# Heads in pairs of 64-row blocks of the array, later parts of queries and keys on GpSimd, and the norm applied by ScalarE

## The chip, the cores and the metric

The program runs on 1 core of one Trainium2 chip. The time is device microseconds (us) of that core; before the change the median of three runs is 969.01 us (965.54 to 971.4). PE is the matrix engine (TensorE), DVE VectorE, ACT ScalarE, POOL GpSimd, and SP the engine that issues most DMAs.

## The reference, cut to what matters

Four sequences of 512 tokens by 128 features pass through four blocks one after the other:

```python
x = L0(x)  # self-attention (masked, rotary), cross-attention to 77 tokens, MLP 128 -> 512 -> 128 (gelu)
x = L1(x)  # attention to 77 tokens (one head), router over 3 experts of width 256, gate
x = L2(x)  # cross-attention to 77 tokens
x = L3(x)  # self-attention (no mask), cross-attention to 77 tokens, MLP
def attn(q, k, v, mask):           # 16 heads of 8 features: two self, three cross
    s = einsum('bqhd,bkhd->bhqk', q, k) / sqrt(8)
    a = softmax(where(mask, s, min))
    return einsum('bhqk,bkhd->bqhd', a, v)
def ln(x): return (x - mean(x)) * rsqrt(var(x) + eps)      # ahead of each part, 8 times a sequence
```

## The kernel before

**Numbers.** The five attentions are a = 0 (self, masked), 1 and 2 (cross), 3 (self), 4 (cross). Queries and keys are split into three bf16 parts (first, rest, rest of the rest) and six products of parts are summed, so a head of 8 features becomes 48 rows of contraction (STACK holds two heads, 96 rows). The parts are written to DRAM and read back stacked (part1_out, parts_out, stack). Projections, MLPs, experts and transposes are in f32.

**Scores twice.** For each head the scores are computed twice. Steps `max` (one per 128 queries and head, 512 keys): PE computes them with the queries as weights, and VectorE takes the row maximum (with the mask added, L1283, where a = 0; without, L1286; four heads of 77 keys at once, L1288). GpSimd splits the maxima into three bf16 parts (`max_parts`, L927 to L930), PE transposes them (`max_t`, L1518, four transposes into 12 partitions), VectorE copies them out (L1297), and a DMA puts them below the stacked queries as six further rows (`max_rows`). Steps `exp`: PE computes the scores again, transposed (128 keys by 512 queries), now less the maximum through these rows (L1530, L1534), where a = 0 with the mask added by a second matmul with an identity (L1532); ScalarE applies exp (L1031). Step `pv` multiplies four such tiles with the values, in f32 and in four column blocks of 32 of the array (L1552, eight records).

**Two heads share 103 rows.** Rows 0 to 95 hold two heads, row 96 a mask row, rows 97 to 102 the maxima of both. The keys are stored once for each head of the pair, with zeros in the other head's rows, so each matmul takes 97 or 103 rows and yields one head.

**Order.** Four lanes, one for each sequence. A planner at the top of the file (class Order) merges each lane's chain of steps and its max, rows, exp and pv streams into one fixed order from costs (HOLDS, TILE_HOLDS) and weights (EAGER, URGE). Each engine runs its part of this order and waits on semaphores that count steps. PSUM has seven banks for all steps but pv, which has the eighth. `keys`, `values`, `hidden` and `gates` are buffers that one lane holds at a time. PE runs short filling matmuls (L759, L1676) where the planner expects a long gap before the first pv.

**Norm and split.** `ln_stats` (VectorE), `ln_rstd` (GpSimd, L917), `ln_norm` (VectorE, four TENSOR_SCALAR of 128x128, L1234), `ln_t` (PE and ScalarE). The split is `part1` or `proj` (ScalarE, first part), then `parts` on VectorE: the rest (L1263 or L1268), its cast (L1269) and the rest of the rest (L1270).

Of the kernel before, what the change touches and what calls it, by code (L numbers as in the profile page):

```python
# [32 lines left out]
P = 128  # L33
B, T, D = 4, 512, 128
LANES = 4
# [9 lines left out]
STACK = 2 * HD * COMBOS  # L45
MASKROW = STACK
MROW = STACK + 1
ROWS = MROW + 6
# [5 lines left out]
NSLOT = 2  # L54
# [13 lines left out]
EARLY_W = (("cols", 32), ("mod_b", NMOD), ("e_b2", E), ("ident", P), ("tail", 2), ("w_rt", 3 * E), ("w_qkv0", 3 * D),  # L68
# [14 lines left out]
    "mods": ("pe", "dve"), "mask_q": ("dve",), "keys_init": ("act",),  # L83
# [5 lines left out]
    "ln_stats": ("dve",), "ln_rstd": ("pool",), "ln_norm": ("dve",), "ln_t": ("pe", "act"),  # L89
    "rope": ("pe", "dve"), "proj": ("pe", "act"), "v": ("pe", "act"),  # L90
    "part1": ("act",), "parts": ("dve",), "part1_out": ("sp",), "parts_out": ("sp",), "stack": ("sp",),
# [11 lines left out]
def tiles(a):  # L103
    return 16 if a in SELF else 4
# [87 lines left out]
def tables():  # L192


    return of(1, ("mods", 0), ("mods", 1), ("mask_q",), ("keys_init", 0), ("keys_init", 1), ("keys_init", 2), *[("mask_t", kb) for kb in range(TB)], ("bias_rows",), ("anchors_",),
              ("e2_t", 0), ("e2_t", 1), ("e2_out", 0), ("e2_out", 1), ("e2_out", 2)) + [("give", "gates")]


def sequence(s):
# [10 lines left out]
HOLDS = {"mods": (4.15, 1.5), "mask_q": (1.8,), "keys_init": (3.2,), "mask_t": (.43, .43), "bias_rows": (4., .56), "anchors_": (7., .4), "e2_t": (.6, .6), "e2_out": (1., .7),  # L210
         "ln_stats": (1.45,), "ln_rstd": (1.05,), "ln_norm": (1.07,), "ctx_stats": (2.,), "ln_t": (.44, .7),
         "ctx_norm": (2.5,), "rope": (.86, .82), "part1": (.56,), "parts": (1.85,), "v": (.89, .6), "ctx_t": (.25, .7),
         "ctx_k": (.8, .8), "gate_cols": (.3,), "ctx_v": (.88, 1.9), "gates": (.4, .5), "ctx_split": (1.62,), "max_parts": (1.1,),
         "max_t": (.32, .33), "pv": (1.03,), "pv_out": (.5,), "heads_t": (.44, .8), "attn_t": (.44, .5), "attn_out": (.89, .65),
# [5 lines left out]
TILE = {("max", 0): (.22, .655), ("max", 3): (.22, .605), ("exp", 0): (.44, .495)}  # L220
TILE_HOLDS = {"max": (.135, .385), "exp": (.22, .49)}
LANDED = {"load": 2.5, "store": 2.2, "part1_out": 2.4, "parts_out": 2.4, "stack": ((4.3, 4.6), (3.,) * HG), "ctx_out": 2.7, "ctx_stack": 2.5, "max_rows": 1.9}
# [3 lines left out]
BANKS, MAX_BANKS, EXP_BANKS, PV_BANKS = 7, 3, 3, 1  # L226
WARM, WARM_FIRST = .22, 24
TABLE_LOAD, TABLE_KEPT = 1.3, -155.5521
RUN_OF = {("mlp_h", 0): True, ("mlp_h", FC - 1): False, ("gate_h", None): True, ("expert_h", 2 * E - 1): False}
EAGER = {"chain": 0.402302, "rows": 0.079655, "max": 0.045613, "exp": 0.067963, "pv": -0.094917, "tables": 0.167988}  # L230
URGE = ((1.48002, 0.56757, -0.01121, -0.28919, 0.53438, 0.18988, -0.51151, -1.49688),
# [3 lines left out]
CLOSING, CORE_PHASE = ("attn_out", "mlp_add", "l1_add"), {0: 0, 1: 1, 2: 4, 3: 5, 4: 6}  # L235
FAIR, CAP = 0.0018983, 75.05742


class Order:
# [4 lines left out]
    def __init__(self):  # L244
# [7 lines left out]
        self.fill = {}  # L252
# [5 lines left out]
    def before(self, item):  # L258
# [7 lines left out]
        if kind == "max":  # L266
            a, hg, t = rest
            first = [me("sp", "stack", a, 0, hg // 2)] + ([me("sp", "stack", a, 1, hg)] if a in SELF else [me("sp", "ctx_stack", CL[a])] + ([me("pool", "bias", 2)] if a == 2 else []))
            second = []
            if len(self.maxima) >= MAX_BANKS:  # L270
                first.append(("dve", self.maxima[-MAX_BANKS]))
            if t == 0 and len(self.rows[lane]) >= 2:
                second.append(("pool", self.rows[lane][-2]))
            return first, second
        if kind == "exp":
            a, hg, t = rest
            first, second = [me("sp", "max_rows", a, hg), ("dve", (1, "e2_out", 2)), ("dve", (1, "mask_t", TB - 1))], []
            if len(self.exps) >= EXP_BANKS:
                first.append(("act", self.exps[-EXP_BANKS]))
            if hg % 2 == 0 and t == 0:  # L280
# [6 lines left out]
            if t % 4 == 0 and len(self.groups) >= NSLOT:  # L287
                second.append(("pe", self.groups[-NSLOT]))
            return first, second
        if kind == "pv":  # L290
            a, hg, kb = rest
            first = [me("act", "exp", a, hg, 4 * kb + 3), me("act", "v", a) if a in SELF else me("act", "ctx_v")]
            return first, []
        if kind == "pv_out":
            return [me("pe", "pv", rest[0], 2 * rest[1] + 1, tiles(rest[0]) // 4 - 1)], []
        if kind == "max_parts":
            return [me("dve", "max", *rest, tiles(rest[0]) - 1)], []
# [6 lines left out]
        if kind == "ln_t":  # L304
            return [me("dve", "ln_norm", *rest), ("dve", (1, "mods", 0 if rest[0] < 4 else 1))], []
        if kind == "ctx_t":
            return [me("pool", "ctx_norm"), ("dve", (1, "mods", 1))], []
        if kind == "ctx_stats":
            return [me("sp", "load"), ("act", (1, "keys_init", 2))], []
# [6 lines left out]
        if kind in ("mask_t", "anchors_"):  # L316
            return [("dve", (1, "mask_q"))], []
        if kind == "rope":
# [11 lines left out]
        if kind == "ctx_stack":  # L330
            return [me("sp", "ctx_out")] + ([me("pe", "exp", {1: 1, 2: 2}[rest[0]], HG - 1, 3)] if rest[0] else []), []
# [9 lines left out]
        if kind == "stack":  # L341
            a, w = rest[:2]
            return [me("sp", "parts_out", a, w), ("act", (1, "keys_init", 1))], []
        if kind == "bias":
            return [me("dve", "ln_norm", QKIN_LN[rest[0]])] + ([me("dve", "gates", 1)] if rest[0] == 3 else []) + ([me("pe", "exp", 1, HG - 1, 3)] if rest[0] == 2 else []), []
# [1400 lines left out]
```

## Time and profile before

| what | value |
|---|---|
| median of 3 runs | 969.01 us |
| span of the profiled execution | 968.4 us, 15733 instructions |
| busy PE / DVE / ACT / POOL | 96% / 73% / 57% / 15% |
| DMA | 57.50 MB, mean 59 GB/s |
| mean granted PE clock | 0.970 |

The profiled execution's own time is not listed beside its span; the span of 968.4 us lies 0.6 us below the median of the runs. Busy time is the union of an engine's instructions; the end of a matmul is modelled, so distances from start to start tell more of PE than lengths. An idle time is put down to what ended it.

### The profile page before, as it was taken

Reading aid. Unit: us, or ns where it says so; the run is one execution under the profiler, and the core shown is the slowest. Engines: PE = TensorE matmul, PEld = TensorE weight load, DVE = VectorE, ACT = ScalarE, POOL = GpSimd, SP = SyncE. Lnnn points to the kernel's source line nnn. Section 1 sums busy time; section 2 is a strip of 40 time slices with the busy share of each in tenths; the row PEclk is TensorE's granted clock in tenths of the full one; section 3 lists DMA queues with packets and bytes.
Section 4 is the critical chain, followed back from the end, with each engine's and each line's share of the span. In section 5 each row is a group of like instructions: output and inputs, shape, how many; then the busy total and the mean of one; then the engine's idle time right before and its main releaser. Section 6 shows DMA issues by size and latency. Waiting matters only on the chain.

```text
span 968.4 us, 15733 instructions
## 1 busy us (share of the span) xinstructions
PE 927.7 (96%) x5130; PEld 417.1 (43%) x5130; DVE 704.5 (73%) x1933; ACT 550.0 (57%) x1033; POOL 146.9 (15%) x388
## 2 busy tenths in 40 slices
PE   8979999999999999999999998999999999999998
PEld 8833533434334344444444544334333434324443
DVE  5688888879888757644454666899699998885742
ACT  5014554654656657684437362377576776686573
POOL 1022002002010012210111120022001112022210
PEclk7878999999999999999999998999999999999999
DMA  8040322013120113000020234012422141004301
GB/s 314 33 114 25 79 68 74 21 43 103 37 83 18 50 33 105 3 8 1 1 67 6 67 91 112 7 47 89 104 73 63 38 116 25 2 19 121 80 3 33
DMA packets 66324, 57.50 MB, mean 59 GB/s; under 512 B 19407, under 2 KB 63427, under 8 KB 65988
## 3 DMA queue, kind: packets, MB, share of 16 engines
q1 hardware_dynamic: 64996, 54.73, 19.9%
q10 hardware_dynamic: 1248, 1.77, 0.5%
q8 instruction: 42, 0.69, 0.3%
q14 instruction: 38, 0.31, 0.1%
HBM read 31.01 MB, written 24.49 MB: 57 GB/s over the span
## 4 chain that ended last, share of the span: by engine, by line
PE 83%; DVE 9%; issue 3%; ACT 2%; DMA 1%; POOL 0%; SPq 0%; ACTq 0%; DVEq 0%; POOLq 0%
PE pv_bank L1552 16%; PE bank L1530 11%; PE bank L1507 11%; PE bank L1532 6%; PE bank L1534 4%; PE bank L1663 3%; PE bank L1658 3%; PE bank L1611 3%; PE bank L1510 3%; PE bank L1612 3%; PE bank L1645 2%; PE bank L1577 2%; PE bank L1518 2%; DVE mx L1286 2%; PE bank L1480 2%
## 5 line engine op out<-in xcount | busy, mean ns | idle before, releaser
L1031 ACT ACTIVATE pr<-bank 128x512 f32<-128x512 f32 (+1 forms) x704 | 371.1, 601 | 150.0 <-PE bank L1532 98.4
L1283 DVE CUSTOM_DVE_ANT_0 bank<-bank,mask_q 128x512 f32<-128x512 f32 x256 | 170.7, 714 | 30.9 <-PE bank L1507 29.3
L1286 DVE TENSOR_REDUCE mx<-bank 128x1 f32<-128x512 f32 x256 | 161.3, 681 | 29.6 <-PE bank L1507 28.8
L1530 PE MATMUL bank<-qs,ks 103*128 103x512 bf16 x512 | 177.5, 385 | 3.5 <-DMA qs<-mrow 2.8
L1507 PE MATMUL bank<-ks,qs 97*128 97x512 bf16 x512 | 165.8, 394 | 8.2 <-issue 7.8
L1552 PE MATMUL pv_bank<-pr,va 128*32 128x512 f32 x1024 | 136.7, 607 | 0.2
L1532 PE MATMUL bank<-mask_k,identb 128*128 128x512 bf16 x256 | 98.4, 384 | 0.0
L1288 DVE TENSOR_REDUCE mx<-bank 128x4 f32<-128x308 f32 x192 | 81.2, 469 | 19.5 <-PE bank L1510 18.9
L1530 PEld LDWEIGHTS bank<-qs,ks 103*128 103x128 bf16 x512 | 46.3, 98 | 113.5 <-ACT pr L1031 37.4
L1507 PEld LDWEIGHTS bank<-ks,qs 97*128 97x128 bf16 x512 | 47.1, 99 | 98.7 <-issue 27.5
L927 POOL CAST mp<-mx 128x16 bf16<-128x16 f32 x80 | 16.4, 205 | 476.6 <-DVE mx L1283 176.1
L917 POOL TENSOR_TENSOR rstd<-var,eps_pow 128x4 f32<-128x4 f32 x32 | 33.8, 1055 | 280.2 <-DVE var L1226 257.0
L1534 PE MATMUL bank<-qs,ksc 103*77 103x512 bf16 x192 | 61.1, 387 | 2.2 <-DMA qs<-mrow 2.0
L1297 DVE COPY mrow<-bank 12x512 bf16<-12x512 bf16 x80 | 33.0, 413 | 36.7 <-PE bank L1518 34.2
L1552 PE MATMUL pv_bank<-pr,vac 128*32 128x512 f32 x384 | 50.6, 603 | 1.3 <-ACT pr L1031 1.3
L1311 DVE TENSOR_TENSOR x<-x,bank 128x512 f32<-128x512 f32 x28 | 19.1, 686 | 44.3 <-PE bank L1577 25.7
L1035 ACT ACTIVATE u<-pv_bank 128x512 f32<-128x512 f32 x40 | 23.9, 596 | 40.8 <-PE pv_bank L1552 40.6
L1066 ACT ACTIVATE hid<-bank,anchors 128x512 f32<-128x512 f32 x24 | 16.5, 687 | 52.2 <-PE bank L1612 52.2
L1510 PE MATMUL bank<-ksc,qs 97*128 97x154 bf16 x384 | 43.4, 234 | 0.5 <-DVE mx L1286 0.5
L1234 DVE TENSOR_SCALAR xn<-x,mv,rstd 128x128 f32<-128x128 f32 x128 | 39.1, 375 | 6.5 <-POOL rstd L917 6.4
L1510 PEld LDWEIGHTS bank<-ksc,qs 97*128 97x128 bf16 x384 | 29.8, 99 | 30.8 <-issue 11.3
L1552 PEld LDWEIGHTS pv_bank<-pr,va 128*32 128x32 f32 x1024 | 20.3, 108 | 47.8 <-ACT pr L1031 30.5
(223 smaller groups left out, 1228.1 us busy)
## 6 DMA issues: line engine op xcount, KB each, us to landing
qs<-q_parts SPq DMA_DIRECT2D x40, 384.0 KB, 4.7
q_parts<-xn SPq DMA_DIRECT2D x20, 384.0 KB, 2.6
ks<-k_parts SPq DMA_DIRECT2D x64, 96.0 KB, 2.3
q_parts<-xn SPq DMA_DIRECT2D x20, 256.0 KB, 2.2
k_parts<-u SPq DMA_DIRECT2D x8, 384.0 KB, 2.4
q_parts<-u SPq DMA_DIRECT2D x20, 128.0 KB, 2.1
qs<-mrow SPq DMA_DIRECT2D x160, 6.0 KB
late<-late_w SPq DMA_DIRECT2D x1, 2432.0 KB, 14.5
```

The costliest lines, as they stand in the source:

```text
L917: pool.tensor_tensor(rstd[s][:, :], var[s][:, :], eps_pow[:, 0:1].to_broadcast([P, TB]), ALU.pow).then_inc(pool_done, 1)
L1031: act.activation(pr[0:K, 4 * (group % NSLOT) + t % 4, :], bank(k)[0:K, :], ACT.Exp, scale=SCALE).then_inc(act_done, 1)
L1234: ins = dve.tensor_scalar(xn[s][:, t, :], x[s][:, t, :], mv[s][:, t, 0:1], rstd[s][:, t:t + 1], ALU.subtract, ALU.mult)
L1283: dve.tensor_tensor_reduce(b[:, :], b[:, :], mask_q[:, qb, :], 1.0, -3e38, ALU.add, ALU.max, dst[:, qb, g, e:e + 1]).then_inc(dve_done, 1)
L1286: dve.tensor_reduce(dst[:, qb, g, e:e + 1], b[:, :], AX.X, ALU.max).then_inc(dve_done, 1)
L1288: dve.tensor_reduce(dst[:, t, :, :].rearrange("p g e -> p (g e)"), b[:, 0:4 * NK].rearrange("p (h n) -> p h n", h=4), AX.X, ALU.max).then_ ...
L1507: ins = pe.matmul(b[:, :], qs[s][0:R, g, qb * P:(qb + 1) * P], ks[s][0:R, e, g, :], start=True, stop=True)
L1510: ins = pe.matmul(b[:, g * 2 * NK:(g + 1) * 2 * NK], qs[s][0:R, 2 * hg + g, t * P:(t + 1) * P], ksc[s][0:R, 2 * hg + g, :, :].rearrange("p ...
L1530: ins = pe.matmul(b[:, :], ks[s][0:ROWS, e, g, kb * P:(kb + 1) * P], qs[s][0:ROWS, g, :], start=True, stop=(a != 0))
L1532: ins = pe.matmul(b[:, :], identb[:, :], mask_k[:, kb, :], start=False, stop=True)
L1534: ins = pe.matmul(b[0:NK, :], ksc[s][0:ROWS, g, e, :], qs[s][0:ROWS, g, :], start=True, stop=True)
L1552: ins = pe.matmul(b[32 * j:32 * j + 32, :], w, pr[:, n + j, :], start=(hg % 2 == 0 and kb == 0), stop=(hg % 2 == 1 and kb == last), skip_g ...
```

## The change

A head now has 64 rows of the array: row 0 the mask row, 1 to 48 the products, 49 to 51 its maxima. The second head of a pair lies at rows 64 to 115. Keys are stored once. A step of `max` or `exp` is a pair of heads in two neighbouring PSUM banks, one matmul for each half of the array, one reduction or one exp over both. Where a = 0 the exp step has eight matmuls of 64 rows by 64 columns, four scores and four masks; mask_s is mask_k with its halves exchanged, made by two DMAs (`mask_swap`). `max_t` is one transpose into 72 columns. On GpSimd come the second and third part of the split, and the negative mean times rstd; ScalarE applies the norm. The constant rows come by DMAs of the start (18 on ScalarE's queue, 2 later on SP's) instead of two ScalarE steps (`keys_init`, L955 and L959) and GpSimd memsets (L753, L909). The stacked queries come in two DMAs instead of one. exp tiles have three slots instead of two. The planner's costs and weights are new, it puts a price on a change of the array's shape (SWITCH, SAME), and so the order is another throughout.

```diff
-STACK = 2 * HD * COMBOS
-MASKROW = STACK
-MROW = STACK + 1
-ROWS = MROW + 6
+HALF = P // 2
+SROW = 1
+STACK = HD * COMBOS
+MROW = SROW + STACK
+ROWS = MROW + 3
-NSLOT = 2
+NSLOT = 3
+MAXW, MAXROWS, MAXCOLS = 16, 48, 72
-BANKS, MAX_BANKS, EXP_BANKS, PV_BANKS = 7, 3, 3, 1
+BANKS, MAX_PAIRS, EXP_PAIRS, PV_BANKS = 7, 2, 2, 1
+ROW_MODES = {"pv": 1, "max": 2, "exp": 2, "weigh": 4}
+SWITCH = .1
...
 # start, ScalarE's queue
+for e in range(2):
+    act.dma_start(ks[0][HALF * e:HALF * e + SROW, :, :], ...).then_inc(loaded_rows, 16)
+    act.dma_start(ks[0][HALF * e + MROW:HALF * e + ROWS, :, :], ...).then_inc(loaded_rows, 16)
+for s in range(LANES - 1):
+    ones_row(act, s, loaded_rows)                       # two DMAs
+for s in range(LANES):
+    for e in range(2):
+        act.dma_start(ksc[s][HALF * e + MROW:HALF * e + ROWS, :, :], ...).then_inc(loaded_rows, 16)
 act.wait_ge(loaded_cond, 16)
 act.activation(cond[:, 1, :], cond[:, 0, :], ACT.Silu).then_inc(set_act, 1)
...
 # GpSimd
 def ln_rstd(k, s, m):
-    pool.tensor_tensor(rstd[s], var[s], eps_pow..., ALU.pow).then_inc(pool_done, 1)
+    pool.tensor_tensor(rstd[s], var[s], eps_pow..., ALU.pow)
+    link(pool, pool_link, n, pool.tensor_scalar(nm[s], mv[s][:, :, 0], -1.0, None, ALU.mult))
+    pool.tensor_tensor(nmr[s], nm[s], rstd[s], ALU.mult).then_inc(pool_done, 1)
+def parts(k, s, a, w):
+    pool.wait_ge(dve_done, count("dve", k))
+    part, rest = [qpart(w, s, c) for c in range(3)], r1[w][s][:, :]
+    link(pool, pool_link, n, pool.tensor_copy(part[1], rest))
+    pool.tensor_tensor(part[2], rest, part[1], ALU.subtract).then_inc(pool_done, 1)
...
 # ScalarE
+def ln_norm(k, s, m):
+    act.wait_ge(pool_done, count("pool", (s, "ln_rstd", m)))
+    for t in range(TB):
+        ins = act.activation(xn[s][:, t, :], x[s][:, t, :], ACT.Identity, scale=rstd[s][:, t:t + 1], bias=nmr[s][:, t:t + 1])
 def exp(k, s, a, hg, p):
-    act.activation(pr[0:K, 4 * (group % NSLOT) + t % 4, :], bank(k)[0:K, :], ACT.Exp, scale=SCALE)
+    act.activation(pr[0:K, at:at + 2, :], pair(k)[0:K, :, :], ACT.Exp, scale=SCALE)
...
 # VectorE
-def ln_norm(k, s, m): ...
 def max(k, s, a, hg, p):
+    if a == 0:
+        for e in range(2):
+            ins = dve.tensor_tensor_reduce(b[:, e, :], b[:, e, :], mask_q[:, qb, :], ..., dst[:, e, g, qb:qb + 1])
+    elif a in SELF:
+        dve.tensor_reduce(dst[:, :, g, qb], b[:, :, :], AX.X, ALU.max)
...
 # TensorE
 def max(k, s, a, hg, p):
     if a in SELF:
-        ins = pe.matmul(b[:, :], qs[s][0:R, g, qb * P:(qb + 1) * P], ks[s][0:R, e, g, :], start=True, stop=True)
+        for e in range(2):
+            r = HALF * e
+            ins = pe.matmul(b[:, e, :], qs[s][r:r + MROW, g, qb * P:(qb + 1) * P], ks[s][r:r + MROW, g, :], start=True, stop=True)
 def exp(k, s, a, hg, p):
+    if a == 0:
+        for e in range(2):
+            r = HALF * e
+            for c in range(2):
+                pe.matmul(b[HALF * c:HALF * (c + 1), e, :], ks[s][r:r + ROWS, g, kb * P + HALF * c:kb * P + HALF * (c + 1)], qs[s][r:r + ROWS, g, :], start=True, stop=False)
+        for e in range(2):
+            r = HALF * e
+            for c in range(2):
+                m = mask_k if c == e else mask_s
+                ins = pe.matmul(b[HALF * c:HALF * (c + 1), e, :], identb[r:r + HALF, r:r + HALF], m[r:r + HALF, kb, :], start=False, stop=True)
+    else:
+        for e in range(2):
+            r = HALF * e
+            ... # one matmul of ROWS rows for each half (77 or 128 keys by 512 queries)
```

## Rows read from the trace of the kernel before

**Rows 1.** The page: span, and busy time of each engine.
```profile
span 968.4 us, 15733 instructions
PE 927.7 (96%) x5130; PEld 417.1 (43%) x5130; DVE 704.5 (73%) x1933; ACT 550.0 (57%) x1033; POOL 146.9 (15%) x388
```
**Rows 2.** The page: granted PE clock in 40 slices, in tenths.
```profile
PEclk7878999999999999999999998999999999999999
```
**Rows 3.** The page: the chain that ended last, by engine.
```profile
PE 83%; DVE 9%; issue 3%; ACT 2%; DMA 1%; POOL 0%; SPq 0%; ACTq 0%; DVEq 0%; POOLq 0%
```
**Rows 4.** Groups by line and shape, PE: busy us, mean ns, idle before.
```profile
L1530 PE MATMUL bank<-qs,ks 103*128 103x512 bf16 x512 | 177.5, 385 | 3.5 <-DMA qs<-mrow 2.8 <-DVE mx L1283 0.7
L1507 PE MATMUL bank<-ks,qs 97*128 97x512 bf16 x512 | 165.8, 394 | 8.2 <-issue 7.8
L1532 PE MATMUL bank<-mask_k,identb 128*128 128x512 bf16 x256 | 98.4, 384 | 0.0
L1534 PE MATMUL bank<-qs,ksc 103*77 103x512 bf16 x192 | 61.1, 387 | 2.2 <-DMA qs<-mrow 2.0 <-ACT pr L1031 0.2
L1510 PE MATMUL bank<-ksc,qs 97*128 97x154 bf16 x384 | 43.4, 234 | 0.5 <-DVE mx L1286 0.5
L1518 PE MATMUL bank<-identb,mp 128*12 128x128 bf16 x320 | 31.5, 222 | 3.0 <-POOL mp L930 3.0
```
**Rows 5.** PE's timeline from 200 us: start, length, instruction.
```profile
200.82 0.82 PE L1507 MATMUL bank<-ks,qs 97*128 97x512 bf16 x3
201.57 1.06 PE L1552 MATMUL pv_bank<-pr,va 128*32 128x512 f32 x8
202.57 0.39 PE L1507 MATMUL bank<-ks,qs 97*128 97x512 bf16 x1
202.79 1.02 PE L1472 MATMUL bank<-xt,early 128*128 128x512 f32 x2
203.65 0.38 PE L1530 MATMUL bank<-qs,ks 103*128 103x512 bf16 x1
203.87 0.38 PE L1532 MATMUL bank<-mask_k,identb 128*128 128x512 bf16 x1
```
**Rows 6.** Groups by line and shape, VectorE.
```profile
L1286 DVE TENSOR_REDUCE mx<-bank 128x1 f32<-128x512 f32 x256 | 161.3, 681 | 29.6 <-PE bank L1507 28.8
L1234 DVE TENSOR_SCALAR xn<-x,mv,rstd 128x128 f32<-128x128 f32 x128 | 39.1, 375 | 6.5 <-POOL rstd L917 6.4
L1297 DVE COPY mrow<-bank 12x512 bf16<-12x512 bf16 x80 | 33.0, 413 | 36.7 <-PE bank L1518 34.2 <-DMA qs<-mrow 1.5
L1270 DVE TENSOR_TENSOR u<-hid,xn 128x512 bf16<-128x512 f32 x20 | 14.8, 740 | 0.7
L1269 DVE CAST xn<-hid 128x512 bf16<-128x512 f32 x20 | 9.1, 453 | 0.7
```
**Rows 7.** Stages: busy us of PE, PEld, DVE, ACT, POOL; clock, DMA, GB/s.
```profile
700.00:800.00 100.00, 98.71 (x590) 35.87 (x586) 92.85 (x189) 69.63 (x133) 13.84 (x41) 1.00 0.26 70
sum 800.00, PE 780.29 PEld 331.30 DVE 599.39 ACT 479.26 POOL 118.80; mean PE 97.54 PEld 41.41 DVE 74.92 ACT 59.91 POOL 14.85
```
**Rows 8.** Groups by line and shape, ScalarE.
```profile
L1031 ACT ACTIVATE pr<-bank 128x512 f32<-128x512 f32 x512 | 271.6, 602 | 137.2 <-PE bank L1532 98.4 <-PE bank L1530 37.3
L967 ACT ACTIVATE pg<-bank,affine 128x77 f32<-128x77 f32 x4 | 1.7, 423 | 0.0
```
**Rows 9.** Groups by line and shape, GpSimd.
```profile
L917 POOL TENSOR_TENSOR rstd<-var,eps_pow 128x4 f32<-128x4 f32 x32 | 33.8, 1055 | 280.2 <-DVE var L1226 257.0 <-PE bank L1507 13.6 <-PE bank L1510 6.5
L942 POOL TENSOR_TENSOR x<-x,bias_b 128x512 f32<-128x512 f32 x8 | 10.7, 1346 | 0.3
```
**Rows 10.** Timeline from 866 us, VectorE and GpSimd.
```profile
865.70 4.02 DVE L1234 TENSOR_SCALAR xn<-x,mv,rstd 128x128 f32<-128x128 f32 x7
866.62 2.50 POOL L942 TENSOR_TENSOR x<-x,bias_b 128x512 f32<-128x512 f32 x2
```
**Rows 11.** The last DMA issue on ScalarE's queue at the start.
```profile
3.53 0.48 ACTq L747 DMA_DIRECT2D qs<-mask_SxS_bk  x1
```

More of the change, by code:

```diff
@@ L101, with pairs @@
 }
-def tiles(a):
-    return 16 if a in SELF else 4
+def pairs(a):
+    return 8 if a in SELF else 2
 def of(s, *steps):
@@ L251, in __init__, with mode_of, turn @@
         self.pv_banks, self.pv_bank, self.pv_after = [None] * PV_BANKS, {}, {}
-        self.fill = {}
+        self.fill, self.mode = {}, 0
+    def mode_of(self, item):
+        return 3 if item[1:3] == ("exp", 0) else ROW_MODES.get(item[1], 0)
+    def turn(self, item):
+        return SWITCH if STEPS[item[1]][0] == "pe" and self.mode_of(item) != self.mode else 0.
     def holds(self, item):
@@ L266, in before @@
         if kind == "max":
-            a, hg, t = rest
+            a, hg, p = rest
             first = [me("sp", "stack", a, 0, hg // 2)] + ([me("sp", "stack", a, 1, hg)] if a in SELF else [me("sp", "ctx_stack", CL[a])] + ([me("pool", "bias", 2)] if a == 2 else []))
             second = []
-            if len(self.maxima) >= MAX_BANKS:
-                first.append(("dve", self.maxima[-MAX_BANKS]))
-            if t == 0 and len(self.rows[lane]) >= 2:
+            if len(self.maxima) >= MAX_PAIRS:
+                first.append(("dve", self.maxima[-MAX_PAIRS]))
+            if p == 0 and len(self.rows[lane]) >= 2:
                 second.append(("pool", self.rows[lane][-2]))
@@ L275, in before @@
         if kind == "exp":
[L276 to L280, printed above, removed]
+            a, hg, p = rest
+            first, second = [me("sp", "max_rows", a, hg), ("dve", (1, "e2_out", 2)), ("sp", (1, "mask_swap"))], []
+            if len(self.exps) >= EXP_PAIRS:
+                first.append(("act", self.exps[-EXP_PAIRS]))
+            if hg % 2 == 0 and p == 0:
                 free = [self.known([dep] if dep else []) for dep in self.pv_banks]
@@ L286, in before @@
                 second.append(me("act", "v", a))
-            if t % 4 == 0 and len(self.groups) >= NSLOT:
+            if p % 2 == 0 and len(self.groups) >= NSLOT:
                 second.append(("pe", self.groups[-NSLOT]))
@@ L395, in start, with bank_times @@
         if freed_by(item):
-            free = [self.known([dep] if dep else []) for dep in self.banks]
-            free = [when for when in free if when is not None]
-            if not free:
+            free = self.bank_times(item)
+            if min(free) >= NEVER:
                 return None
             at = max(at, min(free))
-        return max(at, self.free[STEPS[item[1]][0]]), later
+        return max(at, self.free[STEPS[item[1]][0]] + self.turn(item)), later
+    def bank_times(self, item):
+        free = [0. if not dep else NEVER if dep not in self.end else self.known([dep]) for dep in self.banks]
+        return [max(pair) for pair in zip(free, free[1:])] if item[1] in ("max", "exp") else free
     def run(self, item):
@@ L411, in run @@
         if freed_by(item):
-            n = self.first_free(self.banks)
-            self.bank[item], self.bank_after[item] = n, self.banks[n]
-            self.banks[n] = freed_by(item)
+            free = self.bank_times(item)
+            n = free.index(min(free))
+            taken = range(n, n + 2 if kind in ("max", "exp") else n + 1)
+            self.bank[item], self.bank_after[item] = n, [self.banks[i] for i in taken if self.banks[i]]
+            for i in taken:
+                self.banks[i] = freed_by(item)
+        if STEPS[kind][0] == "pe":
+            self.mode = self.mode_of(item)
         for n, (engine, hold) in enumerate(zip(STEPS[kind], self.holds(item))):
@@ L499, in merge @@
                 del self.taken["values"]
-            if item[1] == "exp" and item[2] in SELF and item[4] == tiles(item[2]) - 1:
+            if item[1] == "exp" and item[2] in SELF and item[4] == pairs(item[2]) - 1:
                 del self.taken[f"keys{item[3]}"]
@@ L693, in build @@
         rt_row = scratch[0:1, sw + 3 * P:sw + 3 * P + E]
-        banks = [ps(f"bank{n}", [P, T]) for n in range(BANKS)]
+        bank_all = ps("bank", [P, BANKS, T])
+        banks = [bank_all[:, n, :] for n in range(BANKS)]
         pv_banks = [ps(f"pv_bank{n}", [P, T]) for n in range(PV_BANKS)]
@@ L769, in _ @@
                 dve.memset(eps_pow[:, :], -0.5)
+                for s in range(LANES):
+                    dve.memset(mp[s][:, :, MAXROWS:MAXCOLS], 0.0)
                 do(dve.memset(va[0][:, :, :, :, :], 0.0))
@@ L800, in free_bank, with pair @@
             def free_bank(pe, step):
-                if BANK_AFTER[step]:
-                    engine, freed = BANK_AFTER[step]
+                for engine, freed in dict.fromkeys(BANK_AFTER[step]):
                     pe.wait_ge(done[engine], count(engine, freed))
                 return banks[BANK[step]]
+            def pair(step):
+                return bank_all[:, BANK[step]:BANK[step] + 2, :]
             def bank(step):
```

302 lines of the change are left out of this document (154 added, 148 removed), and 6 rows, old and new, of the table URGE.

## The prediction

> **What bounds the kernel now.** Read the page first: PE is busy for 927.7 of 968.4 us, VectorE for 704.5, ScalarE for 550.0, GpSimd for 146.9 [rows 1]. The chain of waits runs over PE for 83% of the span and over VectorE for 9% [rows 3], so it is PE's own queue that sets the end, and what the change takes off PE counts until another engine is level with it. PE is idle for 40.7 us (968.4 less 927.7). Its clock is granted in full nearly throughout [rows 2]. Next, the groups by line tell what PE does: 512 + 512 + 256 + 192 score matmuls of 512 columns, 384 of 154 columns, 320 short transposes [rows 4]. Their mean lengths of 385 to 394 ns contain the way through the array; what one costs in a stream is read from starts in PE's timeline: 203.65 to 203.87, that is 0.22 us [rows 5]. Last, the stages: over 100 to 900 us PE is busy for 780.3 of 800 us and VectorE for 599.4, but from 700 to 800 us VectorE has 92.9 beside PE's 98.7 [rows 7]. There the second engine stands close behind.
>
> The profiled span of 968.4 us lies 0.6 us under the median of the runs, so I sum against the span and take the sum as the time.
>
> **Score matmuls in halves.** If two matmuls in different row halves run at once, a pair costs one slot of 0.22 us [rows 5]. Maxima of self-attention: 512 slots become 256, 256 x 0.22 = 56 us less. Exp of a = 0: 256 scores and 256 masks take 512 slots; the 128 new steps have eight matmuls, four at a time in the quarters of the array, so two slots each, 256 slots, 56 us less. Exp of a = 3: 256 slots become 128, 28 us less. Exp of the cross-attentions: 192 become 96, 21 us less. Sum 161 us. The trace shows no matmuls in row halves. The nearest row is pv, whose records lie four side by side in column blocks: eight records take 1.00 us from 201.57 to 202.57, and two records of an f32 matmul on the whole array, with as many columns each, 0.86 us (202.79 to 203.65) [rows 5]. So blocks of the array do run at once, four abreast, and I take rows to do as columns. The bounds: 161 us less if fully at once; if one after the other, the slots of 128, 96 and 256 pairs stay as they are and the masked exp steps go from four slots to eight, 128 x 4 x 0.22 = 113 us more.
>
> Maxima of the cross-attentions: 384 matmuls of 154 columns become 768 of 77, as many columns. They cost 43.4 us now [rows 4]; side by side they would cost half, 22 less; if each of the 768 cost what one of 154 does, 43 more. I take 0, between the ends, since as many weight loads again stand against half the columns.
>
> Transposes of the maxima: 320 become 80. With 128 columns against 512 in 0.22 us, one is 0.055, so 240 fewer are 13 us; by busy time (31.5/320 = 0.098 [rows 4]) 24. I take 13.
>
> **Changes of the array's shape.** Three maxima in a row and then pv take 0.75 us from 200.82 to 201.57, 0.66 of it in slots, so the change into pv costs 0.09; pv's 1.00 less 0.86 puts 0.14 on the way out [rows 5]. Call it 0.1 each. There are now 176 pv steps and 80 transposes into 12 columns (320/4 [rows 4]) in a shape of their own, at most 512 changes. After, the transposes are in the common shape, but the maxima and exps are not, the masked exps have yet another, and 704 steps of them lie among projections and pv. Reading the present order with its 5130 records [rows 1] and its pairs joined, about 930 changes come out instead of some 490. An order that knows the price needs fewer. I take 300 more, 30 us, with ends at 0 and 44.
> By the Trainium skill, TensorEngine Tiling, Key Properties, a change of tiling mode drains the array. The row agrees that it costs. If a drain were the whole way through the array, 0.385 less 0.22 = 0.16 us [rows 4, 5] for each of 440 changes, 70 us would stand in place of 30 and the sum would be 869.
>
> **PE's sum.** 927.7 - 161 - 13 + 30 = 784 us.
>
> **VectorE.** Off it go the norm, 39.1 us; the cast and the last difference of 28 splits, 28 x (0.453 + 0.740) = 33 us; and most of the copy of the maxima, 128 columns for 512: 80 x 0.413 = 33 us now, 16 less, between 0 and 25 [rows 6]. Where a reduction runs over both heads, 128 take the place of 256 of 681 ns; between nothing and half of 174 us is saved. Start-up of an instruction is what it saves, 0.1 each: 13. Together 101, which leaves 603, 77% of PE's 784. From 700 to 800 us, PE loses about 25 and gains 4, down to 78, and VectorE loses 13, down to 80: level. Two level engines need not wait much, since today's 92.9 beside 98.7 [rows 7] do not.
>
> **ScalarE.** The norm is 128 instructions with a scale and a bias for each partition. The nearest row, 77 columns with both, has 423 ns [rows 8]: 54 us at most, pipelined perhaps 40. In exchange 352 exps over 1024 columns replace 704 of 602 ns: between nothing and half of them less. The two initializing steps go. ScalarE has room (57%), so no price; but a norm now waits behind exps in its queue.
>
> **GpSimd.** 28 x 2 instructions of 512 columns: the nearest has two inputs and 1346 ns [rows 9], so 75 us at most, and two further small ones behind each of 32 rstd of 1055 ns. 147 becomes at most 240 us, a quarter of the span. Behind each split stand other lanes' rstd and maxima, which then start up to 2.7 us late.
> One cost goes with it. Seven norm instructions on VectorE take 4.02 us beside two GpSimd additions of 2.50 us, where 375 ns each would be 2.6 [rows 6, 10]. By the Trainium skill, Advanced Engine Details and Errata, VectorE Performance Modes, the second SBUF port of VectorE is shared with GpSimd and they block each other; the row agrees. The rule speaks against 75 us more of GpSimd, but the norm and the split, which it would strike, leave VectorE; by the rule the 16 additions left over from rotary steps would lose 16 x 1.3 = 21 us of an engine with room, by the row as much.
>
> **Latency.** Each norm gets two small GpSimd steps and four slower instructions, about 1 us, eight times a sequence; each split about 1.5 us, seven times. These 18 us of a lane lie beside three other lanes' work, except at the two ends: three or four such steps at the start, one at the end.
>
> **The start.** 18 DMA issues stand ahead of the Silu on ScalarE's queue, which PE's first real work waits for; one issue takes 0.48 us [rows 11]: 9 us, of which some lie under the loads that the Silu's readers wait for. Between 0 and 9, and 2 back from ScalarE's initializing and GpSimd's fills; I take 5. On SP's queue mask_swap's two issues (1 us) stand behind the last mask transpose and ahead of nothing that is due before the first exp.
>
> **Sum.** PE 784, idle as now 41, start 5: 830 us.
>
> **Rivals.**
> *A better mix* (795). With less PE work per score step, VectorE's steps could be spread so that the stages are even, and shape changes stay at today's number: 784 - 30 + 41 = 795. For it: over the whole span VectorE has 77% of PE. Against it: one order, written out in advance, with two pairs of banks instead of three banks for maxima and as many for exps, seven in all.
> *Waits take PE's place* (885). Lanes of 18 us more latency, GpSimd's later splits, ScalarE's later norms, a bank pair held for two heads' reductions (1.3 us). If PE's idle time goes from 41 to what a busy share of 88% leaves, 784/0.88 = 891, less some of the changes of shape in those gaps: 885. For it: 700 to 800 us, where VectorE would stand at the 80 that PE has. Against it: today 92.9 and 98.7 share the same 100 us.
> *The halves run one after the other* (about 1100, slower). Place: each pair of score matmuls. Price: none of the 161 is gained, and the masked exps take 113 more: 968 + 113 - 13 + 30 + 5 = 1103. It decides from the point where under half of the overlap comes: 161 f = 113 (1 - f) + 22 gives f = 0.49. Against it: pv's column blocks [rows 5]; for it: no row shows two row blocks at once.
>
> **How the numbers follow.** The forecast has a chance of 0.60, own range 805 to 865; the better mix 0.16; waits 0.18; halves in a row 0.05; the last 0.01 is for no change. Predicted 830. The range of 780 to 895 takes in the first three with their bounds and leaves out about 0.15. A change of under 0.5% (5 us) can't be told from none by a few runs. Faster: 0.94, same: 0.01, slower: 0.05.
>
> **What would show it.** The two matmuls of a pair start within a few hundredths of a us of each other, and pairs follow each other at 0.22; a masked exp step takes 0.44. PE's busy time near 780, VectorE's near 600, GpSimd's near 230. The norm's instructions stand under ScalarE at 0.3 to 0.45. If PE's share falls below 90% and the chain of waits shows VectorE or ScalarE for a third of the span, waits took over. If pairs follow at 0.44, the forecast is wrong from its first term.

## The result and the profile after

The changed kernel takes 932.27 us (median of 4 runs, 931.22 to 938.73); beside it the kernel before took 970.02 (965.54 to 971.4). The ratio is 0.9641, 95% interval 0.96 to 0.9683. Faster, as predicted, but 102 us short of the forecast of 830 and outside its range of 780 to 895.

The page of the changed kernel, with the lines that answer to [rows 1] and [rows 2]: span, busy time of each engine, granted PE clock in 40 slices; then the shares of the chain of waits, as in [rows 3].

```profile
span 931.5 us, 16298 instructions
...
PE 820.4 (88%) x5762; PEld 332.7 (36%) x5762; DVE 601.1 (65%) x1533; ACT 558.5 (60%) x800; POOL 191.6 (21%) x508
...
PEclk7888997897999999989997999986999999998999
...
PE 64%; DVE 13%; ACT 10%; issue 5%; DMA 4%; SPq 2%; POOL 1%; ACTq 0%; DVEq 0%; POOLq 0%
```

Three sums can be made from such a page. Idle is the span less PE's busy time. The clock loss is the span times what the mean granted clock lacks to 1: the clock has two levels, 1.2 and 2.4 GHz, so a matmul at the lower one takes twice as long. PE's work is its busy time less that loss. Before: idle 40.7, loss 968.4 x (1 - 0.970) = 29, work 899. After, with a mean granted clock of 0.929: idle 111, loss 66, work 754. So PE's work fell by 144 us, and 107 of these came back as idle time and low clock. The sums count low clock in idle time as loss too: by the trace's clock records PE was busy for 53 of 58 us at the lower clock before, and for 114 of 132 us after. With the loss inside its busy time alone (27 and 57 us) the work is 901 and 763, a fall of 138.

The pairs themselves do what the change says. PE's timeline of the changed kernel (start, length, line, tiles, records joined), beside [rows 5]:

```profile
126.28 0.38 PE L1564 MATMUL bank<-ks,qs 49*128 49x512 bf16 x2
126.59 1.06 PE L1621 MATMUL pv_bank<-pr,va 128*32 128x512 f32 x8
127.58 0.41 PE L1591 MATMUL bank<-qs,ks 52*64 52x512 bf16 x4
...
299.98 0.41 PE L1591 MATMUL bank<-qs,ks 52*64 52x512 bf16 x4
300.23 0.38 PE L1596 MATMUL bank<-mask_k,identb 64*64 64x512 bf16 x1
300.23 0.38 PE L1596 MATMUL bank<-mask_s,identb 64*64 64x512 bf16 x2
300.23 0.38 PE L1596 MATMUL bank<-mask_k,identb 64*64 64x512 bf16 x1
300.44 0.38 PE L1591 MATMUL bank<-qs,ks 52*64 52x512 bf16 x4
300.66 0.38 PE L1596 MATMUL bank<-mask_k,identb 64*64 64x512 bf16 x1
300.67 0.38 PE L1596 MATMUL bank<-mask_s,identb 64*64 64x512 bf16 x2
```

Both halves of a pair of maxima (the first line) lie within the 0.38 us of one matmul. Four scores start together at 299.98, four masks at 300.23, the next four scores at 300.44 and their masks at 300.66: a masked step takes 0.43 to 0.46 us. The groups by line that answer to [rows 4], [rows 8] and [rows 9] (busy time in all, mean ns of one, then idle time before and its releasers):

```profile
L1339 DVE TENSOR_REDUCE mx<-bank 128x2 f32<-128x1024 f32 x128 | 152.8, 1220 | 36.5 <-PE bank L1564 35.9
...
L1564 PE MATMUL bank<-ks,qs 49*128 49x512 bf16 x512 | 96.3, 402 | 18.0 <-DVE mx L1336 6.9 <-issue 5.5 <-DMA ks<-k_parts 2.1
...
L1060 ACT ACTIVATE xn<-x,nmr,rstd 128x128 f32<-128x128 f32 x128 | 52.6, 487 | 24.5 <-POOL nmr L974 24.5
...
L1570 PE MATMUL bank<-ksc,qs 49*128 49x77 bf16 x768 | 30.5, 213 | 5.4 <-DMA qs<-q_parts 3.0 <-ACT pr L1096 1.1 <-DVE mx L1341 0.5
...
L994 POOL TENSOR_TENSOR u<-hid,xn 128x512 bf16<-128x512 f32 x20 | 23.1, 1157 | 1.6
...
L1576 PE MATMUL bank<-identb,mp 128*72 128x128 bf16 x80 | 19.9, 248 | 5.0 <-POOL mp L988 2.3 <-DVE xn L1360 1.5 <-ACT pr L1096 0.8
...
L993 POOL CAST xn<-hid 128x512 bf16<-128x512 f32 x20 | 12.2, 611 | 109.3 <-DVE hid L1324 84.4 <-DVE hid L1319 24.9
```

Where PE waits is told by its waits (line, what it waited for, us in all, times, longest):

```profile
PE bank L1591 <- DMA qs<-mrow: 8.4, 6, 2.5
PE bank L1629 <- ACT u L1100: 7.3, 15, 0.8
PE bank L1564 <- DVE mx L1336: 6.9, 11, 0.9
PE bank L1603 <- ACT pr L1096: 5.6, 12, 0.8
...
PE bank L1601 <- DMA qs<-mrow: 5.2, 2, 4.7
PE bank L1601 <- ACT pr L1096: 5.0, 15, 0.6
```

Many pauses, behind VectorE, ScalarE and the DMAs alike: PE's records leave 229 gaps, before 76. All but 15 are under 1 us; these 15 add up to 35 us of the 111. The longest stands behind a row of maxima. The chain of waits from 608 us (start, length, what):

```profile
608.96 0.32 PE bank L1564 x2
609.28 1.02 PE pv_bank L1621 x8
610.30 0.03 issue
610.33 0.38 SPq L931
610.71 0.04 issue
610.75 0.43 SPq L931
611.18 0.04 issue
611.23 0.72 SPq L937
611.95 0.04 issue
611.99 4.53 DMA qs<-mrow
616.52 0.05 issue
616.57 0.61 PE bank L1601
```

SP's queue sends keys (L931) ahead of a row of maxima (L937), and the row takes 4.53 us to land. PE's next step in the written order needs that row, so PE stands from 611.9 to 616.57.

By stretches of 100 us ([rows 7]; columns PE, PEld, DVE, ACT, POOL, granted clock, DMA share, GB/s) the loss stands in the stages of self-attention, where the pairs were to bring most; the stretch from 300 us, with little of it, is beside them for comparison:

```profile
100.00:200.00 100.00, 87.32 (x726) 27.18 (x726) 83.35 (x260) 55.54 (x81) 18.25 (x40) 0.90 0.23 61
...
300.00:400.00 100.00, 93.89 (x775) 36.73 (x774) 53.85 (x163) 69.13 (x102) 19.65 (x61) 1.00 0.12 33
...
600.00:700.00 100.00, 80.97 (x597) 29.60 (x597) 76.89 (x119) 57.44 (x75) 31.37 (x82) 0.86 0.35 83
700.00:800.00 100.00, 87.60 (x659) 27.71 (x652) 73.63 (x112) 76.01 (x93) 18.34 (x52) 0.98 0.23 60
```

No engine is full there: from 600 to 700 us PE has 81 us at a clock of 0.86 and VectorE 77. From the first to the last exp, the first self-attention of the four lanes took 77 to 353 us before and 73 to 371 after, the second 630 to 877 and 587 to 846: 276 and 247 us, now 298 and 259.

### The profile page after: what moved, and what is told of

It is laid out like the page before. It is cut to its first block, busy times and chain, and to the rows that moved or that the text cites. A ratio compares the mean times of both kernels' runs of the same rounds, so it can differ in the third digit from the quotient of the medians.

```text
span 931.5 us, 16298 instructions
## 1 busy us (share of the span) xinstructions
PE 820.4 (88%) x5762; PEld 332.7 (36%) x5762; DVE 601.1 (65%) x1533; ACT 558.5 (60%) x800; POOL 191.6 (21%) x508
## 4 chain that ended last, share of the span: by engine, by line
PE 64%; DVE 13%; ACT 10%; issue 5%; DMA 4%; SPq 2%; POOL 1%; ACTq 0%; DVEq 0%; POOLq 0%
PE pv_bank L1621 14%; ACT pr L1096 6%; DVE bank L1336 5%; PE bank L1564 5%; PE bank L1591 4%; PE bank L1601 4%; PE bank L1727 3%; PE bank L1732 3%; DVE mx L1339 3%; PE bank L1680 3%; DMA qs<-mrow 3%; PE bank L1681 3%; PE bank L1596 3%; PE bank L1714 2%; PE bank L1646 2%
## 5 line engine op out<-in xcount | busy, mean ns | idle before, releaser
L1096 ACT ACTIVATE pr<-bank 128x1024 f32<-128x1024 f32 (+1 forms) x352 | 340.5, 1023 | 121.4 <-PE bank L1596 70.7
L1339 DVE TENSOR_REDUCE mx<-bank 128x2 f32<-128x1024 f32 x128 | 152.8, 1220 | 36.5 <-PE bank L1564 35.9
L1564 PE MATMUL bank<-ks,qs 49*128 49x512 bf16 x512 | 96.3, 402 | 18.0 <-DVE mx L1336 6.9
L1341 DVE TENSOR_REDUCE mx<-bank 128x8 f32<-128x616 f32 x96 | 73.8, 794 | 46.6 <-PE bank L1570 42.7
L1591 PE MATMUL bank<-qs,ks 52*64 52x512 bf16 x512 | 57.0, 435 | 13.2 <-DMA qs<-mrow 8.4
L1060 ACT ACTIVATE xn<-x,nmr,rstd 128x128 f32<-128x128 f32 x128 | 52.6, 487 | 24.5 <-POOL nmr L974 24.5
L1601 PE MATMUL bank<-qs,ks 52*128 52x512 bf16 x256 | 51.9, 425 | 11.7 <-DMA qs<-mrow 5.2
L1596 PE MATMUL bank<-mask_k,identb 64*64 64x512 bf16 x256 | 55.5, 423 | 0.0
L1596 PE MATMUL bank<-mask_s,identb 64*64 64x512 bf16 x256 | 54.5, 423 | 0.0
L1603 PE MATMUL bank<-qs,ksc 52*77 52x512 bf16 x192 | 36.5, 406 | 12.7 <-ACT pr L1096 5.6
```

Of the source, the lines that this page charges most:

```text
L1060: ins = act.activation(xn[s][:, t, :], x[s][:, t, :], ACT.Identity, scale=rstd[s][:, t:t + 1], bias=nmr[s][:, t:t + 1])
L1096: act.activation(pr[0:K, at:at + 2, :], pair(k)[0:K, :, :], ACT.Exp, scale=SCALE).then_inc(act_done, 1)
L1339: dve.tensor_reduce(dst[:, :, g, qb], b[:, :, :], AX.X, ALU.max).then_inc(dve_done, 1)
L1341: dve.tensor_reduce(dst[:, :, :, 2 * p:2 * p + 2], b[:, :, 0:4 * NK].rearrange("p e (g t n) -> p e g t n", g=2, t=2), AX.X, ALU.max).then_ ...
L1564: ins = pe.matmul(b[:, e, :], qs[s][r:r + MROW, g, qb * P:(qb + 1) * P], ks[s][r:r + MROW, g, :], start=True, stop=True)
L1591: pe.matmul(b[HALF * c:HALF * (c + 1), e, :], ks[s][r:r + ROWS, g, kb * P + HALF * c:kb * P + HALF * (c + 1)], qs[s][r:r + ROWS, g, :], st ...
```

## The experiments

All are compared with the kernel before beside them (966.6 to 970.0 us). Idle, loss and work of PE are worked out from each page as above.

| kernel | us | ratio, 95% interval | idle | loss | work | DVE / ACT busy |
|---|---|---|---|---|---|---|
| before | 970.0 | 1 | 41 | 29 | 899 | 705 / 550 |
| after | 932.3 | 0.9641 (0.96 to 0.9683) | 111 | 66 | 754 | 601 / 559 |
| norm_dve | 961.9 | 0.9935 (0.9907 to 0.9963) | 120 | 88 | 752 | 637 / 510 |
| parts_dve | 950.5 | 0.9819 (0.9782 to 0.9857) | 117 | 84 | 754 | 632 / 560 |
| both_dve | 978.1 | 1.0105 (1.0051 to 1.0159) | 134 | 95 | 750 | 668 / 511 |
| before_np | 1024.5 | 1.0585 (1.0554 to 1.0616) | 80 | 45 | 897 | 648 / 599 |
| fillers | 938.5 | 0.9686 (0.9664 to 0.9708) | 58 | 20 | 861 | 603 / 559 |
| dve_half | 920.2 | 0.949 (0.9443 to 0.9536) | 105 | 65 | 752 | 475 / 557 |
| act_half | 914.2 | 0.9453 (0.9421 to 0.9486) | 106 | 53 | 754 | 600 / 419 |
| pe_half | 927.7 | 0.9595 (0.9564 to 0.9625) | 124 | 77 | 728 | 601 / 557 |
| all_half | 863.2 | 0.8928 (0.8897 to 0.896) | 97 | 56 | 713 | 475 / 417 |
| no_rows | 909.9 | 0.9428 (0.9386 to 0.947) | 97 | 51 | 760 | 601 / 558 |
| before_order | 925.1 | 0.9591 (0.9539 to 0.9643) | 29 | 18 | 874 | 706 / 567 |
| after_order | 850.1 | 0.879 (0.8763 to 0.8818) | 62 | 39 | 745 | 601 / 571 |
| pairs_order | 866.4 | 0.8959 (0.8929 to 0.8989) | 74 | 48 | 745 | 663 / 527 |
| np_order | 926.5 | 0.959 (0.9548 to 0.9632) | 34 | 23 | 873 | 639 / 613 |

### The change taken apart, in the orders as they were

norm_dve: the norm back on VectorE.

```diff
-ins = act.activation(xn[s][:, t, :], x[s][:, t, :], ACT.Identity, scale=rstd..., bias=nmr...)
+ins = dve.tensor_scalar(xn[s][:, t, :], x[s][:, t, :], mv..., rstd..., ALU.subtract, ALU.mult)
```

> The changed kernel with the norm back on VectorE (and GpSimd's two small steps gone), the order of all engines otherwise as in the changed kernel. Theory A (the new places of norm and split make the lanes late; PE waits for them): most of the 70 us of added PE idle time shrinks, 932 becomes 900 to 915, PE idle under 85. Theory B (PE waits in its fixed order for evictions, maxima rows and exps; norm's place does not matter): 925 to 940, PE idle 95 to 115. Theory V (VectorE is the bound of the self-attention stages): 39 us come back to it, so slower, 940 to 965.

parts_dve: the split's later parts back on VectorE.

```diff
-link(pool, pool_link, n, pool.tensor_copy(part[1], rest))
-pool.tensor_tensor(part[2], rest, part[1], ALU.subtract)
+do(dve.tensor_copy(parts3[1], rest))
+dve.tensor_tensor(parts3[2], rest, parts3[1], ALU.subtract)
```

> The changed kernel with the second and third part of the split back on VectorE, the order otherwise as in the changed kernel. Theory A: 900 to 920, since each of 28 splits is done some 0.7 us earlier and GpSimd's maxima start earlier. Theory B: 925 to 940. Theory V: 33 us more on VectorE, slower, 940 to 960.

both_dve: both edits at once, so the pairs alone (with all else that came with them: the constant rows by DMA, the third slot of exp tiles, the new order; no run takes these apart).

> The changed kernel with the norm and the later parts of the split both back on VectorE: the pairs of heads alone, in the changed kernel's order. Each alone cost 30 and 18 us. Theory E: VectorE is at 670 us, and the two add up or more: 970 to 1000, slower than the kernel before though its PE work is 144 us shorter. Theory P: the second costs little beside the first: 955 to 970. Theory S: ScalarE has its 53 us back, 925 to 950.

before_np: the two edits the other way round, in the kernel before: only the norm and the split move.

> The kernel before with only the norm on ScalarE and the split's later parts on GpSimd, in its own order; score matmuls over full rows. PE-bound as before: if PE alone sets the end, 960 to 972 (no gain). Theory A: later lanes make it slower, 975 to 1000. Theory V: VectorE loses 72 us and was close behind PE in the stages from 600 to 800, so faster, 945 to 960.

Each move back costs, 30 and 18 us, and both together 46: inside the ranges that theory V and, for both, theory E gave. So in this order it isn't these moves that the changed kernel suffers from. But the pairs alone in this order are slower than the kernel before (978), and the moves alone in the old order cost 56 us (1024, outside every expectation). PE's work is 750 to 754 us in all four forms with pairs and 897 to 899 in both without: only idle time and clock loss move. Taken apart within a fixed order, both parts of a change that gains look like losses. Something else, which fits the parts to each other, is in play.

### Is it the clock?

fillers: 2658 short matmuls of 128 columns in 180 places where the changed kernel's PE paused (the expectation counts a pair in the two halves as one, 1678).

```diff
+if step in FILLERS:
+    b = free_bank(pe, step)
+    for _ in range(FILLERS[step]):
+        ... # matmuls of identb into the step's own bank, ahead of the step
```

> The changed kernel with 1678 short extra matmuls (pairs of 128 columns in halves for max and exp, 128 columns on the whole array elsewhere; results overwritten) ahead of the 180 steps at which PE waited over 0.1 us, so that PE works while it waits. Theory C (the low clock costs 37 us more than before because PE pauses): low-clock time falls from 134 us to under 80, the time to 900 to 920. If the clock follows the halved array use, not the pauses: low-clock time stays near 134 and the time at 930 to 950.

The granted clock of the changed kernel and of this one:

```profile
die 0 (median of its cores): 931.5 us, clock 0.929
```

```profile
die 0 (median of its cores): 938.3 us, clock 0.979
```

With the pauses filled the clock stays up, though the score matmuls still use halves of the array: the low clock follows the pauses. Some of the fillers take the whole array, but after_order, below, has the same halves and no fillers, and points the same way: 111 pauses of over 0.05 us for 211, and 77 us at 1.2 GHz for 132. The time did not fall to 900 to 920 but rose by 6 us. The fillers add 107 us to PE's work, more than the 53 us of idle time that they take up, so what the clock alone costs is not settled by this run.

### Which engine holds the order up?

dve_half: maxima of self-attention over columns 256 to 511 alone.

```diff
-dve.tensor_reduce(dst[:, :, g, qb], b[:, :, :], AX.X, ALU.max)
+dve.tensor_reduce(dst[:, :, g, qb], b[:, :, T // 2:T], AX.X, ALU.max)
```

> The changed kernel, its order kept; the mask's addition with its maximum and the row maxima of the self-attentions read columns 256 to 511 alone (the scale of the exp is a thousandth, so that nothing overflows). Left out: half the columns of these maxima. That takes about 137 us off VectorE (96 x 0.25 + 128 x 0.6 + some) and makes each eviction of a bank of scores up to 0.6 us shorter; PE's and ScalarE's work stay. Theory E (PE's pauses are waits for the evictions of score banks and what follows them): PE's idle time falls from 110 to under 70 and the time to 860 to 895. Theory P (PE's own work and its clock set the time): 920 to 940. Theory S (ScalarE's exps are what the stages wait for): 915 to 935, with the VectorE pauses replaced by waits for ScalarE.

act_half: each exp over half the columns.

```diff
-act.activation(pr[0:K, at:at + 2, :], pair(k)[0:K, :, :], ACT.Exp, scale=SCALE)
+act.activation(pr[0:K, at:at + 2, T // 2:T], pair(k)[0:K, :, T // 2:T], ACT.Exp, scale=SCALE)
```

> The changed kernel, its order kept; each exp of two heads runs over columns 256 to 511 of both alone (512 elements for 1024). Left out: the exp of the other columns, whose places hold ones. About 352 x 0.43 = 150 us off ScalarE, each step of exps up to 0.43 us shorter. Theory E (VectorE's evictions): 905 to 930, PE's waits for the exp banks gone (25 us) and the others left. Theory P: 920 to 940. Theory S: 860 to 895.

pe_half: products with the values over half the columns for the middle key blocks.

```diff
-ins = pe.matmul(b[32 * j:32 * j + 32, :], w, pr[:, n + j, :],
+cs = slice(0, T if kb == last or (kb == 0 and hg % 2 == 0) else T // 2)
+ins = pe.matmul(b[32 * j:32 * j + 32, cs], w, pr[:, n + j, cs],
```

> The changed kernel, its order kept; the products of probabilities and values of the middle key blocks run over 256 columns for 512. Left out: half the columns of these products. About 34 us off PE, nothing off the others. Theory P: 895 to 905, the time falls by all of it. Theory E and theory S: 922 to 935, since PE only waits longer, and the granted clock falls further (under 0.92).

all_half: all three.

> The changed kernel, its order kept, with the three reductions at once: maxima over half the columns (137 us off VectorE), exps over half the columns (150 us off ScalarE), products of the middle key blocks over half the columns (34 us off PE); the scale of the exp a thousandth. Left out: those columns. Alone they brought 12, 18 and 4 us. Theory O (PE's pauses come from the order in which the steps are written out and from the way that a result takes from engine to engine, whichever engine is slow): the gains only add up or a little more, 885 to 900, and PE stays idle for 90 us or more. Theory M (engines cover each other: where one is made faster the next one is late): all three at once bring much more than their sum, 800 to 860, with PE idle for under 70 us.

no_rows: the rows of maxima are not sent; the diff takes the DMA of `max_rows` and the waits for it away, and the rows hold a constant.

> The changed kernel, its order kept; the rows of maxima are not sent into the queries any more (their place holds a constant from the start), so that no exp waits for the maxima of its heads; maxima, their split, transpose and copy are still made. Left out: the subtraction of the maxima, and 80 DMAs; the scale of the exp is a thousandth. Theory R (the row's way from the maxima to the scores, DMA landing included, holds PE: 25 us of idle time are put down to it): 870 to 905. Theory O (in the written order another wait comes next): 912 to 930, the pauses at these places taken over by waits for score banks.

No single engine: 127 us less of VectorE bring 12 us, 139 less of ScalarE 18, 26 less of PE's work 5. Theories E, S and P each had an engine whose own run was to show 860 to 905, and none did: all three fall as the whole cause. All three reductions together bring 69, twice their sum of 35 (41 of the 69 are PE's work): they cover for each other, as theory M had it, though PE still idles 97 us, as theory O had it; 863 lies between the ranges of the two. Without the rows the kernel gains 22 us, idle time and clock loss together 30; the 910 lies between the ranges of theories R and O. The rows' way is a cause, but of a fifth of the 102 us that the forecast missed.

### The order itself

Then the steps were left as they are and their order changed. One thing goes with the order: the planner's own filling matmuls, which it sets where it expects a long gap. The list of steps is a string, one letter a step, in place of the choice by weights; it was found by moving single steps to and fro under the planner's durations. The same edit was made for the kernel before, for the pairs alone (as both_dve) and for the moves alone (as before_np), each with an order sought for its own steps.

```diff
-            for lane, stream in enumerate(streams):
-                ... # the stream whose head has the lowest key by EAGER, URGE, OWN, SAME
+            if written:
+                n = ord(written.pop(0)) - ord("a")
+                best = 0., streams[n % 4 if n < 20 else 0][("chain", "rows", "max", "exp", "pv", "tables")[n // 4]]
```

> The changed kernel with the same steps and instructions, in another order: the list of steps is written out as a string, found by moving single steps to and fro under the planner's own durations (those of the norm, the split and the scale and bias step taken from the trace). Nothing is left out. PE's own work should stay at 757 us. Theory O (the pauses come from the order in which the steps stand): idle and low clock fall to half or less, 757 + 55 + 35 = 847, between 825 and 875. Theory W (the pauses belong to the ways between the engines, which any order has): 915 to 940.

> The kernel before with the same steps and instructions in an order found in the same way. Nothing is left out. PE's work of 901 us stays. Theory O: idle 37 and clock loss 30 fall to some 15 and 20: 930 to 945. Theory W: 955 to 975.

> The pairs of heads alone (norm and later parts of the split on VectorE, as before), in an order found in the same way for these steps. Nothing is left out. In the changed kernel's order this took 978 us. Theory O: 845 to 890, so most of the gain is the pairs'; the moves off VectorE are worth the difference to the changed kernel in its own new order, 5 to 30 us. Theory W: 950 or more.

> The kernel before with only the norm on ScalarE and the later parts of the split on GpSimd, in an order found in the same way for these steps. Nothing is left out. In its old order this took 1024 us. Theory O: 930 to 950, no gain over the kernel before in its new order, since PE's work of 901 us stays the bound. Theory W: 1000 or more.

The pages of after_order (with its first waits of PE) and of before_order:

```profile
span 846.2 us, 16148 instructions
...
PE 784.1 (93%) x5690; PEld 319.5 (38%) x5690; DVE 601.2 (71%) x1533; ACT 570.9 (67%) x808; POOL 191.2 (23%) x508
...
PEclk7767999999999999999999999999999999999999
...
PE 70%; DVE 6%; ACT 3%; issue 3%; DMA 2%; SPq 2%; POOL 0%; DVEq 0%; ACTq 0%; POOLq 0%
```

```profile
PE bank L1568 <- issue: 7.4, 3, 3.2
PE bank L1440 <- PEq L845: 4.5, 1, 4.5
PE bank L1568 <- DVE mx L1340: 4.1, 7, 0.7
PE bank L1607 <- DMA qs<-mrow: 3.5, 4, 1.5
...
PE bank L1595 <- DMA qs<-mrow: 2.9, 2, 1.8
```

```profile
span 921.0 us, 15517 instructions
...
PE 891.9 (97%) x5004; PEld 405.2 (44%) x5034; DVE 705.6 (77%) x1933; ACT 567.3 (62%) x1039; POOL 144.9 (16%) x388
...
PEclk7799999999999999999999999999999999999999
```

The same steps take 850 us in another order, 82 less than in their own; the waits for rows are 1.8 us at most, where one had 4.7, and after the first four slices no slice has a clock below nine tenths. VectorE's busy time is the same to 0.1 us; ScalarE's is 12 us longer, 10 of it for eight more loads of its function tables (ACT_TABLE_LOAD). Idle time and clock loss fall from 177 to 101 us, somewhat less than the half that theory O named. Its ranges of time held for the pairs' two kernels; the two without pairs came out 5 and 4 us below them. Theory W falls in all four kernels: the order is a cause of the pauses.

The filling matmuls of the kernel before and of the changed one, beyond those of the start that all have:

```profile
L1676 PE MATMUL pv_bank<-ones 128*128 128x128 f32 x96 | 13.8, 315 | 0.0
```

```profile
L1745 PE MATMUL pv_bank<-ones 128*128 128x128 f32 x72 | 10.7, 317 | 0.0
```

In after_order and before_order none are left, in pairs_order 8 and in np_order 22. So the expectations' "nothing is left out" doesn't hold for them, and up to 11 of the 82 us can be theirs. They account for the 9 us by which PE's work fell in after_order, and for 14 of the 25 in before_order. Another 7 there can be records that its trace lacks: it has 5004 matmuls beside 5034 weight loads, and 30 at 0.22 us are 7. In np_order the fillers are 8 of 24 us; the rest is not explained.

The order is not the whole cause. It was worth 45 us to the kernel before as well (970 to 925). With orders sought alike, PE's work falls by 129 us from before_order to after_order (874 to 745) and the time by 75 (925.1 to 850.1): idle time and clock loss still rise by 54, from 47 to 101, where they rose by 107 in the planner's orders. So about half of what came back belongs to the order; no run tells what the other half belongs to. Two things stand in every order of the pairs and no run takes them apart: two pairs of banks each for maxima and exps instead of three single banks, and PE steps that are shorter while the ways from engine to engine need not be.

Of the 75 us the pairs alone bring 59 (866.4), the moves off VectorE 16 more beside the pairs, and nothing without them (926.5 against 925.1, though VectorE has 67 us less). Nothing shows that these orders are the best ones, so a few us between two of them may be the search's.

## Why the prediction failed

- **PE's sum: right within 6 us, in part by luck.** 161 off the scores, 13 off the transposes and 30 on for changes of shape make 144; PE's work fell by 144, or by 138 with the loss inside its busy time alone. Pairs start together, the masked step takes 0.43 to 0.46 us for the 0.44 of the text, and the rival of halves in a row falls with this. But two amounts lie in that agreement and pull apart. The maxima of the cross-attentions, put at 0, fell by 13 us, from 43.4 [rows 4] to 30.5. And at each pause the last matmul counts with its whole way through the array, some 0.39 us for a slot of 0.22 [rows 4, 5]; with 211 pauses of over 0.05 us for 57 before, that is an estimated 26 us more of busy time.
- **The changes of shape: right.** From the pair of maxima at 126.28 to pv at 126.59 it takes 0.31 us for a slot of 0.22, and from there to the scores at 127.58 it takes 0.99 for the 0.86 of the text: 0.09 on the way in, 0.13 on the way out. Counted by the shapes of the matmuls in the traces, there are about 760 changes for 470 before (leaving out matmuls of four rows or columns and fewer), 290 more for the 300 of the text. The dearer case of 0.16 us would make these 46 us, 16 more than the sum has; the starts speak against it. By the Trainium skill, TensorEngine Tiling (Array Packing), Key Properties, a change of mode drains the array; the trace agrees that a change costs, with these 0.09 and 0.13 us.
- **VectorE, ScalarE, GpSimd: right.** 601 for 603; 559 with room left; 192 for at most 240. The reduction over two heads saves 8.5 us of busy time (161.3 [rows 6] to 152.8) for the 13 of the text. The norm's instruction takes 0.487 us by itself, above the 0.3 to 0.45 foreseen, and four take 1.65 in the chain of waits.
- **The start: 5 us too dear.** PE's first real matmul starts at 12.42 us. It did at 12.29 before: the 18 issues end at 9.8 us and the Silu behind them at 11.3, while VectorE's own set-up lasts until 11.6. They cost 0.1 us.
- **"PE 784, idle as now 41": wrong, and this is the step that failed.** Idle time was 111 us. The text argued from two engines at 92.9 and 98.7 of 100 us that level engines need not wait [rows 7]. That held in that order. With every step of attention changed, the order was a new one, and PE waits in it for whatever its next step needs, an eviction, an exp, a row behind keys on SP's queue. after_order shows how much of this is the order: the same steps idle for 62 us there. It also shows that the order isn't all, since 62 is still above the 41, and above the 29 of before_order; what holds PE in that part stays open.
- **The clock: a term the sum did not have.** Its loss went from 29 to 66 us with the pauses (27 to 57 inside PE's busy time). The sum took PE's busy time as fixed. With before's idle time and loss, 754 + 41 + 29 = 824 would have stood beside the forecast of 830. By the Trainium skill, TensorE: Matmul & The Clock Gate, HAM oscillation — how this bites in real kernels, an engine that waits again and again between bursts of matmuls drops to half rate each time. The trace agrees in part: 19 spells at 1.2 GHz for 8 before, but 211 pauses. Just ahead of nine of the spells PE had stood for over 1 us at a stretch, ahead of the other ten only in pauses of under 1 us.
- **The rival "waits take PE's place"** had the right mechanism with 0.18. Its busy share of 88% came out to the per cent; its 885 lacked the clock's 37 us and took some shape changes back. Its second sign did not come: VectorE and ScalarE have 13% and 10% of the chain of waits, not a third. It deserved the larger chance: nothing in the rows bore on idle time in an order that the trace had not run.

## What to carry to other kernels

Split the bounding engine's time into work at full clock, clock loss and idle time, and predict each: work can be summed from rows, while the idle time of one written-out order need not hold in another. If the steps of a fixed order get shorter and the time falls by less, give the same steps another order before blaming an engine, and compare the old kernel in an order sought the same way: here that splits the shortfall into a part that is the order's and a part that is not. Undoing parts of a change inside an order that was made for the whole prices the order along with the parts.

## What the runs showed of the hardware

Two matmuls in the row halves of the array, and four in its 64x64 quarters, run at once: the pairs and fours above follow each other at 0.21 to 0.25 us, where one matmul on the whole array takes 0.22. A change of the array's shape cost 0.09 us into pv and 0.13 out of it. The low clock cost 57 us of PE's busy time in a kernel whose longest pause is 4.7 us; ten of its 19 spells came with no pause of 1 us or more just ahead. Rows of maxima of 6 KB landed in 1.93 to 4.53 us in the chain of waits, where the planner reckons with 1.9; the slowest had transfers of keys and queries ahead of it in the queue, which no run takes away.
